# Destination pass of a two-layer graph network: SP begins five of a block's eight window loads, ACT three

## Chip, cores and metric

One NeuronCore of one Trainium2 chip. The metric is the device time of one execution in microseconds. Before the change it is 1642.04 us, the median of three runs (1640.85 to 1642.48). TensorE does the matrix products, VectorE (DVE) the elementwise work and the running sums, ScalarE (ACT) activations and copies, GpSimd (POOL) the gathers by index. SyncE (SP) computes nothing; it and ACT start the ordinary DMA transfers from their own instruction queues (SPq and ACTq in the profile).

## What is computed

100000 nodes with 64 features, 50000 edges sorted by destination. The reference, cut to what matters:

```python
h = relu(layernorm(x))
seg_sum  = segment_sum(edge_attr, src);  seg_max = segment_max(edge_attr, src)
seg_mean = seg_sum / max(cnt, 1)
x = x + (relu([seg_sum, seg_max, seg_mean, u] @ W1 + b1) @ W2 + b2)
h = relu(layernorm(x))
agg = segment_sum(h[src], dst)
x = x + relu(agg @ W.T + b)
```

## The kernel before, in words

The kernel has two passes. The source pass (to about 1000 us, with a sort ahead of it) makes the first layer and writes the node table to HBM. The destination pass (from about 900 us, when its first gathers can start) makes the second. The change touches the destination pass alone.

Edges are worked in 98 blocks of 512 (`BLOCKS`), nodes in 98 blocks of 1024 (`STEP`). Every engine runs an unrolled loop over an iteration number `n`, in which each step works on a block some iterations back: `DST_TAKE` 2, `DST_CONV` 3, `DST_UP` 4, `DST_REC` 5, `DST_WIN` 9, `DST_HOT` 11, `DST_EXP` 12, `DST_ADD` 13, `DST_PUT` 15. The order on each engine is the order of the program; between engines there are semaphores.

- POOL (L589) gathers the 512 node rows of an edge block with four indirect DMAs. It runs ahead by a ring of eight buffers and then waits until ACT has normalised the block that held the buffer (`h_ok`).
- DVE takes the moments of the rows, ACT the deviation (L751), and ACT normalises in four steps (L759), which releases POOL's buffer.
- TensorE transposes (L1480), ACT copies (`take_turned`, L767), TensorE multiplies with the weights (`conv`, L1488). ACT and DVE split the result into three bf16 parts (L700, L705, L706 on ACT; L1134, L1138 on DVE), and ACT stores the block's 512 records, 392 bytes each, to HBM (`store_rec`, L712).
- For a block of 1024 nodes the edges are found as eight windows of 112 consecutive records, one for each 128 nodes. Each window is one DMA from a row number that is computed on the chip: a register load from `start_row` (L380 on SP, L673 on ACT) reads the row numbers, and each DMA takes two register instructions and the issue itself. SP begins the first four (`windows`, L392), ACT the last four (`upper_windows`, L680). Both first wait until the record block two ahead is stored (L384, L677) and until TensorE has freed the window buffer, which is one of four (L386, L678).
- DVE waits for all eight loads (`relative`, L1144), makes one-hot matrices (L1160), and TensorE expands the windows to nodes with 24 products (`expand`, L1443). DVE adds the dense rows of `x` (L1182).
- SP loads and stores the dense rows, 512 KB for a pair of blocks each way (L402, L406), in every second iteration, behind its window loads.

ACT's iteration ends with the window loads, so the next iteration's normalise stands directly behind them:

```python
if valid(n - DST_REC):
    store_rec(1, n - DST_REC)
if valid(n - DST_WIN):
    upper_windows(n - DST_WIN)
```

Of the kernel before, what the change touches and what calls it, by code (L numbers as in the profile page):

```python
# [30 lines left out]
PER = 8  # L31
WP = 112
CONST = (125, 122)
AHEAD = 2
REC = 98
KEY = 96
GROUPS = 800
# [15 lines left out]
WRING = 4  # L53
# [3 lines left out]
DST_TAKE, DST_CONV, DST_UP, DST_REC, DST_WIN, DST_HOT, DST_EXP, DST_ADD, DST_PUT = 2, 3, 4, 5, 9, 11, 12, 13, 15  # L57
assert BLOCKS % 2 == 0 and N <= BLOCKS * STEP and PAD % STEP == 0
assert HALF_E < 2 ** LOW and LOW_TOP < 255 * 256 and PAD + HIGH_ADD < 2 ** 17
assert BT * REC <= DUMMY // P * D  # L60


def valid(n):

    return 0 <= n < BLOCKS


def build(nc, x, src, dst, edge_attr, u, W1, b1, W2, b2, W, b, out):
    T = nc.dram_tensor("node_table", [ROWS, D], F32).ap()
    rows_src = nc.dram_tensor("rows_src", [3, POS], F32).ap()  # L70
    rows_dst = nc.dram_tensor("rows_dst", [1, POS], F32).ap()
    recs = [nc.dram_tensor(f"records{s}", [(BLOCKS + 1) * BLK, REC], F32).ap() for s in range(2)]

    with ExitStack() as ctx:
        def sb(name, shape, dt=F32):
            return ctx.enter_context(nc.sbuf_tensor(name, shape, dt))
# [7 lines left out]
        def several(name, k):  # L84
            return [sem(f"{name}_{b_}") for b_ in range(k)]
# [88 lines left out]
        start_row = [sb(f"start_row{s}", [1, GROUPS], I32) for s in range(2)]  # L174
# [11 lines left out]
        hid = [sb(f"hid{b_}", [P, BLK]) for b_ in range(2)]  # L186
        rec = [sb(f"rec{b_}", [P, BT, REC]) for b_ in range(RRING)]
        win = [sb(f"win{b_}", [P, 8, REC]) for b_ in range(WRING)]
        rest = [sb(f"rest{b_}", [P, BT, D]) for b_ in range(2)]
# [70 lines left out]
        win_in = several("win_in", WRING)  # L260
# [34 lines left out]
        def words(tile):  # L295
            return tile[:, :, :].rearrange("p s w -> p (s w)").bitcast(BF16).rearrange("p (s w) -> p s w", w=2 * REC)

# [28 lines left out]

        def rec_rows(side, n, width=REC):
            return recs[side][BLK * n:BLK * (n + 1), :].rearrange("(p t) r -> p (t r)", t=BT)

        @block.sync  # L330
        def _(sp):
# [44 lines left out]
            def windows(side, m):  # L376

                g = BLOCKS * side + m
                starts = start_row[side][0:1, PER * m:PER * (m + 1) if side == 0 else PER * m + PER // 2]
                _, at = nc.values_load_multi_w_load_instructions(starts, engines=[mybir.EngineType.SP], min_val=0, max_val=E,  # L380
                                                                 skip_runtime_bounds_check_because="each start is a count of rows, lowered to its limit on the chip")
                for n in range(AHEAD + 1) if m == 0 else [min(m + AHEAD, BLOCKS - 1)]:
                    stored = BLOCKS * side + n
                    sp.wait_ge(rec_out[stored % RRING], 16 * (stored // RRING + 1))  # L384
                if g >= WRING:
                    sp.wait_ge(expanded, g - WRING + 1)  # L386
                for q in range(PER // 2):
                    if side == 0:
                        sp.dma_start(win[g % WRING][0:WP, 2 * q:2 * q + 2, :],
                                     recs[side][bass.ds(at[2 * q], 2 * WP), :].rearrange("(a p) r -> p a r", a=2)).then_inc(win_in[g % WRING], 16)  # L390
                    else:
                        sp.dma_start(win[g % WRING][0:WP, q, :], recs[side][bass.ds(at[q], WP), :]).then_inc(win_in[g % WRING], 16)  # L392

            def load_dense(side, k, table):
                if k >= 2 or side == 1:
# [16 lines left out]
            for n in range(BLOCKS + SRC_PUT + 2):  # L412
                if n == SRC_WIN:
                    sp.wait_ge(s_preset, WRING)
                    sp.wait_ge(s_tail, 64)
                    sp.wait_ge(s_start, 1)
                if valid(n - SRC_WIN):
                    windows(0, n - SRC_WIN)
                if (n - SRC_HOT) % 2 == 0 and valid(n - SRC_HOT):
                    load_dense(0, (n - SRC_HOT) // 2, x)  # L420
                if (n - SRC_PUT) % 2 == 0 and valid(n - SRC_PUT):
                    store_dense(0, (n - SRC_PUT) // 2, T)
# [69 lines left out]
        def _(pool):  # L492
# [3 lines left out]
            def link(ins):  # L496
                step[0] += 1
                ins.then_inc(s_pool, 1)
                pool.wait_ge(s_pool, step[0])
# [15 lines left out]
            link(g.tensor_copy(base_f[:, :], base_i[:, :]))  # L515
            link(g.iota(limit_i[:, :], [[BLK, GROUPS // PER], [0, PER]], base=(AHEAD + 1) * BLK - 2 * WP, channel_multiplier=0))
            link(g.tensor_copy(limit[:, :], limit_i[:, :]))
# [115 lines left out]
        def _(act):  # L633
            s = nc.scalar
# [31 lines left out]
                                        scale=share[:, BT * n + t:BT * n + t + 1])  # L666
                last.then_inc(scaled, 1)

            def upper_windows(m):

                g = BLOCKS + m
                starts = start_row[1][0:1, PER * m + PER // 2:PER * (m + 1)]
                _, at = nc.values_load_multi_w_load_instructions(starts, engines=[mybir.EngineType.Activation], min_val=0, max_val=E,  # L673
                                                                 skip_runtime_bounds_check_because="each start is a count of rows, lowered to its limit on the chip")
                for n in range(AHEAD + 1) if m == 0 else [min(m + AHEAD, BLOCKS - 1)]:
                    stored = BLOCKS + n
                    act.wait_ge(rec_out[stored % RRING], 16 * (stored // RRING + 1))  # L677
                act.wait_ge(expanded, g - WRING + 1)  # L678
                for q in range(PER // 2):
                    s.dma_start(win[g % WRING][0:WP, PER // 2 + q, :], recs[1][bass.ds(at[q], WP), :]).then_inc(win_in[g % WRING], 16)  # L680

            def load_rows(k):

# [12 lines left out]
            def upper(k):  # L696
                act.wait_ge(m_ok, k + 1)
                if k >= RRING:
                    act.wait_ge(rec_out[k % RRING], 16 * (k // RRING))
                s.copy(rec_words[k % RRING][:, :, 0:D], delta(k)).then_inc(upper_ok, 1)  # L700

            def middle(side, n):
                k = BLOCKS * side + n
                act.wait_ge(rest_ok, k + 1)
                s.copy(rec[k % RRING][:, :, KEY], rn[side][:, BT * n:BT * (n + 1)])  # L705
                s.copy(rec_words[k % RRING][:, :, D:2 * D], high_half[k % 2]).then_inc(middle_ok, 1)  # L706

            def store_rec(side, n):
                k = BLOCKS * side + n
                act.wait_ge(middle_ok, k + 1)  # L710
                act.wait_ge(lower_ok, k + 1)
                s.dma_start(rec_rows(side, n), rec[k % RRING][:, :, :].rearrange("p t r -> p (t r)")).then_inc(rec_out[k % RRING], 16)  # L712
# [36 lines left out]
            def deviation(n):  # L749
                act.wait_ge(var_ok, n + 1)  # L750
                s.activation(sd[n % 2][:, :], mv[n % 2][:, :, 1], ACT.Sqrt, bias=eps_t[:, :]).then_inc(sd_ok, 1)  # L751

            def normalize(n):
                k = BLOCKS + n
                act.wait_ge(norm_ok, n + 1)
                if n >= 2:
                    act.wait_ge(ht_ok, n - 1)
                for t in range(BT):
                    last = s.activation(hn[n % 2][:, t, :], xa[k % XRING][:, t, :], ACT.Relu,  # L759
                                        bias=nmr[n % 2][:, t:t + 1], scale=rstd[n % 2][:, t:t + 1])  # L760
                last.then_inc(h_ok, 1)

            def take_turned(n):
                act.wait_ge(ht_ok, n + 1)
                if n >= 2:
                    act.wait_ge(m_ok, BLOCKS + n - 1)
                s.copy(agg[n % 2][:, :], p_g[n % 2][:, 0:2 * P]).then_inc(hts_ok, 1)  # L767

            act.wait_ge(s_fast, 1)
            with act.If(act.value_load(fast[0:1, 0:1], min_val=0, max_val=1)):  # L770
                for n in range(BLOCKS + DST_WIN):
                    if valid(n - 1):
                        normalize(n - 1)
                    if valid(n):
                        deviation(n)
                    if valid(n - DST_TAKE):
                        take_turned(n - DST_TAKE)
                    if valid(n - DST_UP):
                        upper(BLOCKS + n - DST_UP)
                    if valid(n - DST_REC):  # L780
                        middle(1, n - DST_REC)
                    if valid(n - DST_REC):
                        store_rec(1, n - DST_REC)
                    if valid(n - DST_WIN):
                        upper_windows(n - DST_WIN)
            with act.Else():
                with s.Fori(0, BLOCKS) as n:
                    act.wait_ge(g_var, n + 1)
# [750 lines left out]
```

## Time and profile before

| | |
|---|---|
| median of three runs | 1642.04 us (1640.85 to 1642.48) |
| the profiled execution | 1640.11 us |
| its span, first to last instruction | 1638.2 us |
| busy: TensorE, DVE, ACT, POOL | 901.2, 992.7, 551.2, 850.9 us |
| DMA moved | 253.92 MB, mean 155 GB/s |

Issuing a DMA, loading a register and waiting do not count as busy, so ACT's 551.2 us leave out what it spends on starting transfers; those stand as ACTq in the chain of waits and in the timeline. "Issue" in a row of waits is time for which the profile shows no releaser. POOL counts from the first to the last instruction of a gather's issue, not until its data has landed.

### The profile page before, as it was taken

The page shows a single profiled execution, that of the slowest core. Times are in us where ns is not written, and L with a number is a line of the kernel's source. Part 1 is how long each engine was busy: PE and PEld are TensorE (multiplying, and loading weights), DVE is VectorE, ACT ScalarE, POOL GpSimd, SP SyncE. Part 2 cuts the span into 40 slices and gives each one's busy share as a digit, 9 for nine tenths or more (in the row PEclk, how much of TensorE's full clock was granted, in tenths as well). Part 3 has the DMA queues.
Part 4 walks back from the last instruction along what each step waited for, and adds up shares of the span by engine and source line. Part 5 has one row for each costly group of instructions (what it writes and reads, how often), then busy time and mean ns, then how long its engine had stood idle before and what let it go on. Part 6 is the DMA issues. An engine that isn't in the chain of part 4 may idle for free.

```text
span 1638.2 us, 28924 instructions
## 1 busy us (share of the span) xinstructions
PE 901.2 (55%) x8466; PEld 642.9 (39%) x8466; DVE 992.7 (61%) x2746; ACT 551.2 (34%) x1726; POOL 850.9 (52%) x863
## 2 busy tenths in 40 slices
PE   0120146878888888888894113454554554454553
PEld 0010023555555655555563112333333333343342
DVE  9899945677777777777784113444444444444454
ACT  0300223344444444444441223343333333333340
POOL 4733175566666666666600755555555555555400
PEclk9985556798899898989988555555555555555555
DMA  1000012677778777777787115687768776868789
GB/s 42 0 0 0 16 39 71 169 207 203 209 213 221 202 209 208 212 212 212 208 225 213 27 34 123 146 190 186 176 165 199 168 191 146 204 157 203 180 196 218
DMA packets 486482, 253.92 MB, mean 155 GB/s; under 512 B 417656, under 2 KB 449372, under 8 KB 486322
## 3 DMA queue, kind: packets, MB, share of 16 engines
q1 hardware_dynamic: 376066, 157.65, 39.1%
q10 hardware_dynamic: 85168, 75.08, 15.2%
q0 software_dynamic: 25088, 19.32, 5.9%
q8 instruction: 69, 1.13, 0.3%
q14 instruction: 91, 0.75, 0.1%
HBM read 159.45 MB, written 92.43 MB: 154 GB/s over the span
## 4 chain that ended last, share of the span: by engine, by line
ACT 20%; ACTq 19%; another core or an unknown queue 19%; issue 16%; DVE 14%; PE 8%; DMA 2%; POOL 1%; SPq 1%; DVEq 0%; POOLq 0%
ACTq L680 9%; ACT hn L759 6%; ACT xa L665 5%; ACTq L686 4%; ACTq L712 4%; ACT hid L693 3%; ACT rec L706 3%; ACTq L673 2%; DVE ka L976 2%; DVE kb L976 2%; DVE ka L977 1%; DVE kb L977 1%; ACT rec L700 1%; POOL xa L589 1%
## 5 line engine op out<-in xcount | busy, mean ns | idle before, releaser
L589 POOL DMA_INDIRECT xa<-node_table,gi x392 | 370.1, 944 | 364.1 <-ACT hn L759 160.3
L577 POOL DMA_INDIRECT xa<-in_edge_attr_dram,gi x392 | 404.8, 1033 | 265.1 <-issue 93.5
L759 ACT ACTIVATE hn<-xa,nmr,rstd 128x64 f32<-128x64 f32 x392 | 140.4, 429 | 373.0 <-issue 232.4
L1228 DVE RECIPROCAL rstd<-sd 128x4 f32<-128x4 f32 x98 | 17.5, 178 | 329.6 <-ACT sd L751 227.1
L1480 PE MATMUL p_g<-ident,hn 128*128 128x128 f32 x196 | 66.7, 442 | 166.9 <-ACT hn L759 106.8
L700 ACT CAST rec<-p_m 128x256 bf16<-128x256 f32 x164 | 60.5, 369 | 284.6 <-remote 270.2
L1125 DVE TENSOR_TENSOR_SCAN feats<-c_rows,feats,p_g 64x512 f32<-64x512 f32 x97 | 122.9, 1267 | 18.7 <-remote 13.5
L693 ACT ACTIVATE hid<-p_z,bias_z 128x512 f32<-128x512 f32 x98 | 113.1, 1154 | 47.6 <-issue 15.3
L1420 PE MATMUL p_z<-feats,w_s 96*128 96x512 f32 x196 | 126.2, 731 | 3.1 <-issue 3.1
L1127 DVE TENSOR_TENSOR_SCAN feats<-c_rows,feats,p_g 32x512 f32<-32x512 f32 x97 | 123.2, 1271 | 1.4
L1428 PE MATMUL p_m<-w_s,hid 128*128 128x64 f32 x784 | 123.2, 307 | 0.3 <-issue 0.3
L1428 PEld LDWEIGHTS p_m<-w_s,hid 128*128 128x128 f32 x784 | 108.4, 214 | 12.3 <-issue 1.1
L665 ACT ACTIVATE xa<-xa,share 128x32 f32<-128x32 f32 x392 | 91.7, 306 | 48.1 <-issue 48.0
L1480 PEld LDWEIGHTS p_g<-ident,hn 128*128 128x128 f32 x196 | 29.1, 203 | 195.2 <-ACT hn L759 124.0
L1134 DVE TENSOR_TENSOR rest<-p_m,rec 128x256 f32<-128x256 f32 x164 | 68.8, 420 | 60.0 <-ACT rec L700 40.7
L1488 PE MATMUL p_m<-wd,agg 128*128 128x128 f32 x264 | 81.2, 456 | 32.6 <-remote 19.2
L1443 PE MATMUL p_u<-win,oneh 128*128 128x64 bf16 x792 | 53.9, 239 | 72.0 <-issue 48.8
L1443 PE MATMUL p_t<-win,oneh 128*128 128x64 bf16 x792 | 54.9, 238 | 69.6 <-issue 49.9
L1138 DVE TENSOR_TENSOR rec<-rest 128x256 bf16<-128x256 f32 x196 | 82.2, 419 | 0.3
L1443 PE MATMUL p_z<-win,oneh 128*128 128x64 bf16 x768 | 51.3, 239 | 53.8 <-issue 37.3
L1412 PEld LDWEIGHTS p_g<-ident,xa 128*64 128x64 f32 x392 | 49.4, 128 | 79.6 <-issue 72.2
L1443 PEld LDWEIGHTS p_u<-win,oneh 128*128 128x128 bf16 x792 | 45.6, 127 | 86.2 <-issue 86.0
(277 smaller groups left out, 1872.0 us busy)
## 6 DMA issues: line engine op xcount, KB each, us to landing
records<-rec ACTq DMA_DIRECT2D x196, 196.0 KB
win<-records SPq DMA_DIRECT2D x392, 85.8 KB
node_table<-dout SPq DMA_DIRECT2D x49, 512.0 KB
din<-node_table SPq DMA_DIRECT2D x49, 512.0 KB
out_dram<-dout SPq DMA_DIRECT2D x49, 512.0 KB
din<-in_x_dram SPq DMA_DIRECT2D x48, 512.0 KB
c_rows<-rows_src ACTq DMA_DIRECT2D x141, 128.0 KB
win<-records SPq DMA_DIRECT2D x392, 42.9 KB
```

Source lines behind the costliest of these rows:

```text
L577: g.indirect_dma_start(out=xa[n % XRING][:, t, 0:FE], out_offset=None, in_=edge_attr, in_offset=bass.IndirectOffsetOnAxis(ap=gi[0][:, BT * ...
L589: g.indirect_dma_start(out=xa[k % XRING][:, t, :], out_offset=None, in_=T, in_offset=bass.IndirectOffsetOnAxis(ap=gi[1][:, BT * n + t:BT * ...
L665: last = s.activation(xa[n % XRING][:, t, FE:2 * FE], xa[n % XRING][:, t, 0:FE], ACT.Copy, scale=share[:, BT * n + t:BT * n + t + 1])
L680: s.dma_start(win[g % WRING][0:WP, PER // 2 + q, :], recs[1][bass.ds(at[q], WP), :]).then_inc(win_in[g % WRING], 16)
L693: s.activation(hid[n % 2][:, :].rearrange("p (t n) -> p n t", n=P), p_z[n % 2][:, :].rearrange("p (n t) -> p n t", t=BT), ACT.Relu, bias=b ...
L759: last = s.activation(hn[n % 2][:, t, :], xa[k % XRING][:, t, :], ACT.Relu, bias=nmr[n % 2][:, t:t + 1], scale=rstd[n % 2][:, t:t + 1])
L1125: v.tensor_tensor_scan(f[0:64, :], c[0:64, at:at + BLK], p_g[n % 2][0:64, :], first[0:64], ALU.mult, ALU.add)
L1127: v.tensor_tensor_scan(f[64:96, :], c[64:96, at:at + BLK], p_g[n % 2][0:32, :], first[64:96], ALU.min, ALU.max).then_inc(feats_ok, 1)
L1420: mm(p_z[n % 2][:, :], w1_s[:, :], feats[n % 2][:, :], start=True, stop=True).then_inc(z_ok, 1)
L1428: last = mm(p_m[n % 2][:, D * t:D * (t + 1)], hid[n % 2][:, P * t:P * (t + 1)], w2_s[:, :], start=False, stop=t == BT - 1)
L1443: last = mm(to[:, D * s:D * (s + 1)], oneh[1][m % HRING][:, s, :], win_words[k % WRING][:, s, D * w:D * (w + 1)], start=w == 0, stop=w == 2)
L1480: last = tr(p_g[n % 2][:, P * h:P * (h + 1)], hn[n % 2][:, 2 * h:2 * h + 2, :].rearrange("p t d -> p (t d)"), ident[:, :])
```

## The change

A constant `BY_ACT = 3` says how many of a block's eight window loads of the destination pass ACT begins, the last three. SP begins the first five. The register loads read as many row numbers as each has loads. The loads themselves, their order on each queue, the waits ahead of them and the semaphore on which DVE waits are as before, and the source pass keeps its form.

```diff
+BY_ACT = 3
@@ windows, on SP
-                starts = start_row[side][0:1, PER * m:PER * (m + 1) if side == 0 else PER * m + PER // 2]
+                starts = start_row[side][0:1, PER * m:PER * (m + 1) - (BY_ACT if side == 1 else 0)]
...
-                for q in range(PER // 2):
-                    if side == 0:
+                if side == 0:
+                    for q in range(PER // 2):
...
-                    else:
-                        sp.dma_start(win[g % WRING][0:WP, q, :], recs[side][bass.ds(at[q], WP), :]).then_inc(win_in[g % WRING], 16)
+                    return
+                for q in range(PER - BY_ACT):
+                    sp.dma_start(win[g % WRING][0:WP, q, :], recs[side][bass.ds(at[q], WP), :]).then_inc(win_in[g % WRING], 16)
@@ upper_windows, now last_windows, on ACT
-                starts = start_row[1][0:1, PER * m + PER // 2:PER * (m + 1)]
+                starts = start_row[1][0:1, PER * (m + 1) - BY_ACT:PER * (m + 1)]
...
-                for q in range(PER // 2):
-                    s.dma_start(win[g % WRING][0:WP, PER // 2 + q, :], recs[1][bass.ds(at[q], WP), :]).then_inc(win_in[g % WRING], 16)
+                for q in range(BY_ACT):
+                    s.dma_start(win[g % WRING][0:WP, PER - BY_ACT + q, :], recs[1][bass.ds(at[q], WP), :]).then_inc(win_in[g % WRING], 16)
```

## Rows read from the trace of the kernel before

**Rows 1.** The page's chain that ended last, shares of the span by engine.
```profile
ACT 20%; ACTq 19%; another core or an unknown queue 19%; issue 16%; DVE 14%; PE 8%; DMA 2%; POOL 1%; SPq 1%; DVEq 0%; POOLq 0%
ACTq L680 9%; ACT hn L759 6%; ACT xa L665 5%; ACTq L686 4%; ACTq L712 4%; ACT hid L693 3%; ACT rec L706 3%; ACTq L673 2%; DVE ka L976 2%; DVE kb L976 2%; DVE ka L977 1%; DVE kb L977 1%; ACT rec L700 1%; POOL xa L589 1%
```

**Rows 2.** Windows: busy us (instructions) by engine; then clock, DMA share, GB/s.
```profile
core 0: us, PE busy (x) PEld busy (x) DVE busy (x) ACT busy (x) POOL busy (x), PEclk, DMA share, GB/s
1040.00:1550.00 510.00, 252.41 (x2248) 191.52 (x2248) 237.46 (x1123) 189.48 (x668) 282.52 (x300) 0.50 0.75 179
1550.00:1590.00 40.00, 21.98 (x210) 17.32 (x210) 22.56 (x100) 18.06 (x65) 0.00 (x0) 0.50 0.84 201
```

**Rows 3.** By line: ns min/median/max; L680 from 1040, L380 before 1000, L380 after.
```profile
L680 ACTq DMA_DIRECT2D win<-records x300: 3/324/1707, 1041.3 to 1549.2; - x150
...
L380 SPq TENSOR_LOAD <-start_row x101: 134/527/2427, 266.7 to 996.5; - x101
...
L380 SPq TENSOR_LOAD <-start_row x86: 4/302/1355, 1037.2 to 1598.2; - x86
```

**Rows 4.** Timeline of ACT after POOL's last gather: start us, us, line.
```profile
1555.76 1.43 ACT L759 ACTIVATE hn<-xa,nmr,rstd 128x64 f32<-128x64 f32 x4 [3.56 <-issue]
...
1589.40 1.43 ACT L759 ACTIVATE hn<-xa,nmr,rstd 128x64 f32<-128x64 f32 x4 [2.84 <-DVE rec L1138]
```

**Rows 5.** Timeline of ACT, 1324 to 1342: one pair of blocks.
```profile
1324.75 1.43 ACT L759 ACTIVATE hn<-xa,nmr,rstd 128x64 f32<-128x64 f32 x4 [5.77 <-PE p_u L1443]
...
1328.27 1.82 ACTq L680 DMA_DIRECT2D win<-records  x4
1330.19 1.43 ACT L759 ACTIVATE hn<-xa,nmr,rstd 128x64 f32<-128x64 f32 x4 [2.90 <-issue]
...
1333.72 4.61 ACTq L680 DMA_DIRECT2D win<-records  x4
1338.43 1.43 ACT L759 ACTIVATE hn<-xa,nmr,rstd 128x64 f32<-128x64 f32 x4 [5.69 <-PE p_t L1443]
```

**Rows 6.** Timeline of POOL, 1324 to 1342: a run of eight gathers.
```profile
1326.45 0.95 POOL L589 DMA_INDIRECT xa<-node_table,gi  x1 [3.63 <-ACT hn L759]
1327.70 0.94 POOL L589 DMA_INDIRECT xa<-node_table,gi  x1 [0.30 <-issue]
...
1335.63 0.94 POOL L589 DMA_INDIRECT xa<-node_table,gi  x1 [0.30 <-issue]
1340.13 0.94 POOL L589 DMA_INDIRECT xa<-node_table,gi  x1 [3.55 <-ACT hn L759]
```

**Rows 7.** Timeline of TensorE (PE), 1324 to 1342.
```profile
1337.96 0.44 PE L1443 MATMUL p_t<-win,oneh 128*128 128x64 bf16 x5 [0.50 <-issue]
```

**Rows 8.** Waits from 1040 (POOL to 1550, others 1590): total us, times, longest.
```profile
POOL xa L589 <- ACT hn L759: 141.6, 46, 8.4
...
SPq L386 <- remote: 105.4, 24, 7.4
...
DVE rel L1144 <- DMA win<-records: 0.7, 1, 0.7
```

**Rows 9.** Timelines of SP, 1324 to 1342 and 1036 to 1100.
```profile
1324.60 7.54 SPq L392 DMA_DIRECT2D win<-records  x8
...
1052.24 12.08 SPq L392 DMA_DIRECT2D win<-records  x8
...
1065.05 0.12 SPq L406 DMA_DIRECT2D out_dram<-dout  x1
1065.75 12.16 SPq L392 DMA_DIRECT2D win<-records  x8
```

**Rows 10.** Chain of waits in order of time, 1300 to 1340: window loads on ACT.
```profile
1314.52 0.32 ACTq L680
1315.00 0.32 ACTq L680
```

**Rows 11.** Timeline of ACT, 1103 to 1123.
```profile
1109.93 1.10 ACT L759 ACTIVATE hn<-xa,nmr,rstd 128x64 f32<-128x64 f32 x3 [2.85 <-issue]
...
1117.99 0.37 ACT L767 COPY agg<-p_g 128x256 f32<-128x256 f32 x1 [6.44 <-remote]
...
1122.10 1.10 ACT L759 ACTIVATE hn<-xa,nmr,rstd 128x64 f32<-128x64 f32 x3 [3.07 <-issue]
```

More of the change, by code:

```diff
@@ L667, in scale_attr, with last_windows @@
                 last.then_inc(scaled, 1)
-            def upper_windows(m):
+            def last_windows(m):
                 g = BLOCKS + m
-                starts = start_row[1][0:1, PER * m + PER // 2:PER * (m + 1)]
+                starts = start_row[1][0:1, PER * (m + 1) - BY_ACT:PER * (m + 1)]
                 _, at = nc.values_load_multi_w_load_instructions(starts, engines=[mybir.EngineType.Activation], min_val=0, max_val=E,
@@ L784, in _ @@
                     if valid(n - DST_WIN):
-                        upper_windows(n - DST_WIN)
+                        last_windows(n - DST_WIN)
             with act.Else():
```

## The prediction, as put on record

> **What bounds the kernel now.** I began with the page's chain: ACT and its queue hold 39% of it and the largest line is ACT's own issue of window loads, L680 [rows 1]. The change touches only the destination pass, so I cut that pass into stages. GpSimd (POOL) gathers node rows during 1040 to 1550 us and has nothing left after 1550 [rows 2]. The 300 issues on L680 in the first stage are 75 blocks [rows 3], so a block takes 510 / 75 = 6.8 us there. After POOL has finished, six blocks lie between the normalise steps at 1555.76 and 1589.40 [rows 4]: 5.61 us a block, with DMA busier than before (0.84 against 0.75). So DMA does not hold the first stage, and something tied to POOL costs 1.2 us a block.
>
> Next the pair of blocks on ACT [rows 5]. The first block goes from 1324.75 to 1330.19, 5.44 us, with no wait: six small ACT steps, the record store, the register load, four window loads. The second goes from 1330.19 to 1338.43, 8.24 us, and differs in one row: the same four loads take 4.61 us in place of 1.82.
>
> Then POOL over the same time [rows 6]. It starts at 1326.45, when ACT's normalise has freed a buffer, runs eight gathers of 0.94 us at a pitch of 1.25 to 1336.57 (1335.63 + 0.94), and waits 3.55 us for the next normalise, which starts at 1338.43. TensorE is slow in the same stretch and gets back to its pace at 1337.96 [rows 7]; ACT's last load goes out then too. That is 1.4 us after POOL's last gather. So it stands at 22 of the 25 runs of eight in this stage; the other 25 blocks have a run of four of their own. The pair is therefore a loop: eight gathers 10.1, tail 1.4, what ACT still has to issue (about 0.45, one load), normalise and hand-over 1.7; together 13.6 us. POOL waits for ACT's normalise 46 times, 141.6 us [rows 8]. ACT's sequencer is a link of this loop, but it is not the whole of it.
>
> SP carries the other four loads and the two dense transfers. It waits on L386 (a window freed by TensorE) for 105.4 us in 24 places [rows 8]. This slack is uneven: the eight loads of 1324.60 take 7.54 us, those of 1052.24 take 12.08, and there SP is busy from 1052.24 to 1065.17 and starts again at 1065.75 [rows 9], 12.9 of 13.5 us.
>
> **The change part by part.** (1) One window load leaves ACT. Undisturbed, the loads start 0.48 us apart (1314.52, 1315.00 [rows 10]); that pitch holds the two register instructions and the DMA issue. (2) The register load reads three values, not four. SP's reads of eight values take 527 ns and of four 302 ns [rows 3]: 56 ns a value. ACT loses 0.48 + 0.06 = 0.54 us a block, 53 us over 98 blocks, and SP gains as much. The Trainium skill (Runtime: NRT & Kernel Launch, Instruction fetch mechanics) puts a register load at about 200 ns a register; by it the part would be 0.68 us a block and 67 us in all. The rows differ (56 ns), and the rows decide. (3) The bytes, the number of DMAs and what waits on a window (one semaphore, eight loads) stay. DVE waits on a window load once from 1040 to 1590, 0.7 us [rows 8], so nobody is near this yet. (4) No wait is added. Behind the longer SP run stand its dense load L402 and dense store L406, and the next block's loads; on ACT everything behind the loads moves up, the normalise first.
>
> What of the 0.54 us reaches the end depends on the stage; the sum is against the profiled execution, 1640.1 us (span 1638.2 and 1.9 around it).
> - Before 1040, 7 blocks: at most 3.8; the pipeline still fills, so I take two thirds: -2.5.
> - 1040 to 1550, the 25 pairs with a run of eight: the first block's 0.54 is hidden behind POOL, whose eight gathers cannot go faster. What counts is the one load left when the slow stretch ends. Bounds: 0 (ACT is held by TensorE's expand, which ends in the same moment) and 2 x 0.54. I take 0.45, nearest to the load seen after the stretch: -11.
> - The 25 single blocks: 5.4 us can fall to POOL's pitch, 4 x 1.25 = 5.0, so 0.4 each, 10 in all. Bounds 0 and -13. I take half, since a shorter pause of POOL makes the next run one of eight: -5.
> - 1550 to 1590, 7 blocks, ACT bound: 7 x 0.54 = 3.8, less a little as DMA is at 0.84: -3.5.
> - The last 9 blocks, DMA mostly full: ACT's part gains up to 2.7, and SP's last window, ahead of the last dense load, costs 0.54 at the very end: -1.5.
>
> Sum -23.5: 1616.6 us profiled. The median of the runs lies 1.9 above the profiled execution, so 1618.5 us. That takes off 0.3 of 6.8 us a block, less than half of what leaves ACT.
>
> **The rivals.**
> A, *the full saving*. If the slow stretch is a number of slow instructions and not a time, ACT has a quarter fewer of them and the second block gains 0.54 or more. All 98 blocks then give 0.54, 53 us, less 3 at the end: 1592. For it: in the slow stretch ACT's loads are what is slow [rows 5]. Against it: its end follows POOL's by a constant.
>
> B, *slower: ACT slips past the slow stretch*. The normalise of the second block now comes 2 x 0.54 = 1.08 us earlier, and the third load is out about 7.9 us after POOL's start; in the runs of eight the slow stretch reaches ACT 6.8 to 8.7 us after that start, in three of them later. If ACT gets its normalise out first, POOL gets a buffer and runs on: twelve gathers, and TensorE stays slow until POOL stops. The trace has this case: ACT normalises at 1109.93, then waits 6.44 us for TensorE at 1117.99, and the next normalise is at 1122.10, 12.2 us later [rows 11]. Price: twelve gathers 14.9, tail 1.4, the rest of ACT's block 5.3 (5.8 from 1117.99 to POOL's next gather, less 0.54): 21.6 us for three blocks against 20.4. With all 75 blocks so: +30, less 7.5 won in the other stages: about 1664. It decides from where half of the blocks go this way (7.2 against 6.6 us a block).
>
> C, *slower: SP becomes the bound*. In pairs like that of 1052.24 SP has 0.6 us left, and the two added loads with their registers need 1.08. SP's loop becomes 14.0 us against 13.5. If this state, seen in the first four pairs of the stage, becomes the rule, 37 pairs x 0.5 = +18, less 7.5: 1653. Against it: SP's 105 us of waits. The Trainium skill (DMA: Bandwidth & Descriptors, Queues, rings and completion order) says that SP has one ring on each DMA engine and that its descriptors are taken in ring order. By it the moved load also stands behind SP's dense transfers, which on ACT's ring it did not. No row shows such a delay from 1040 to 1590 but the 0.7 us above; it would add to C, not replace it.
>
> D, *the POOL stage doesn't move*. If ACT's part of the loop is covered by TensorE's slow expand, only the other stages gain, 7.5 us: 1634.5. For it: ACT's L680 and TensorE's expand leave the slow stretch together.
>
> E, *nothing arrives*: gains outside are lost to the full DMA queues: 1642.
>
> **How the numbers follow.** Forecast 0.36, A 0.17, D 0.14, E 0.09, B 0.13, C 0.11. The likeliest gives 1618.5 us, by itself 1606 to 1629. For eight in ten the range must take in part of A on one side and C on the other: 1592 to 1653. A measurement of this kernel can tell 0.2%, 3.3 us. Faster: forecast, A and most of D, 0.64; same: E and the rest of D, 0.13; slower: B and C, 0.23.
>
> **What would show it.** Right: an undisturbed block on ACT at 4.9 us, with the three loads at 1.3; runs of eight gathers with a pause of about 3.1 us; a block of 6.5 us in 1040 to 1550 and of 5.1 after POOL's end; SP's waits on L386 down by some 20 to 40 us. A shows as a slow block under 7.2 us. B shows as POOL runs of twelve and more waits of ACT's agg copy (L767) on TensorE. C shows as L386 waits near nothing and DVE rel waiting for window loads. The forecast fails if ACT is not a link of the loop at all, or if the slow stretches change their number or place with ACT's pace, which no row of before can tell.

## The result, and the profile after

The change made the kernel **slower by 0.4%**: 1642.99 us median of 42 runs (1627.99 to 1665.44) against 1635.81 us of 42 runs of the kernel before beside them (1620.33 to 1653.88); ratio 1.0042, 95% interval 1.0021 to 1.0063. The forecast was 1.4% faster. In the numbers below, a kernel's time is always read against the kernel before in the same group of runs: 1635.50 us for e1 to e4, 1640.08 for e5 to e8, 1626.74 for e9 to e11, 1629.87 for e12. The ratios and their intervals leave out the executions that lie over 1.5% above the fastest of their kernel; the medians in us do not.

The profiled execution of the kernel after took 1629.66 us (span 1627.9), 13 us under its median, and that of the kernel before 1640.11 us. So these totals must not be read as the change's time. Who waits for whom can be read, with care: there is one trace of each kernel, and single executions of one kernel differ by 2%. The lines are two further down than before (L680 is L682, L392 is L394); SP's register load L380 is L381 and its wait L386 is L387. The other kernels have shifts of their own: L394, L395 or L398 are SP's window loads, L387 or L391 its wait for a free window. The chain by engine and by line:

```profile
ACT 17%; ACTq 17%; another core or an unknown queue 16%; issue 16%; DVE 15%; SPq 9%; PE 4%; DMA 3%; POOL 1%; DVEq 0%; POOLq 0%
ACTq L682 6%; ACT hn L761 5%; SPq L394 5%; ACTq L675 5%; ACT xa L667 4%; ACTq L688 3%; ACTq L714 3%; ACT hid L695 2%; ACT rec L708 2%; DVE ka L978 2%; DVE kb L978 2%; SPq L390 2%; DVE kb L979 1%; DVE ka L979 1%
```

Two things differ from [rows 1]. SP's queue holds 9% in place of 1%. And on ACT the window loads fell from 9% to 6%, but the register load in front of them (L675, before L673) rose from 2% to 5%. The instructions that touch the list of row numbers, from 1000 us on, as ns minimum/median/maximum and first and last start, show why:

```profile
L675 ACTq TENSOR_LOAD <-start_row x96: 701/1078/2306, 999.9 to 1604.2; - x96
L381 SPq TENSOR_LOAD <-start_row x95: 4/524/2120, 999.9 to 1611.0; - x95
```

Before, ACT's load of four numbers had a median of 319 ns:

```profile
L673 ACTq TENSOR_LOAD <-start_row x96: 307/319/1037, 1004.3 to 1619.3; - x96
L380 SPq TENSOR_LOAD <-start_row x95: 4/302/1355, 1001.7 to 1621.2; - x95
```

**Three numbers take 0.76 us longer than four** (1078 - 319), and five on SP take 0.22 us longer than four (524 - 302). One block on ACT with nothing slow in it, of the kernel after:

```profile
1311.64 1.43 ACT L761 ACTIVATE hn<-xa,nmr,rstd 128x64 f32<-128x64 f32 x4 [3.69 <-issue]
...
1314.21 0.41 ACTq L714 DMA_DIRECT2D records<-rec  x1
1316.09 1.41 ACTq L682 DMA_DIRECT2D win<-records  x3
1317.60 1.43 ACT L761 ACTIVATE hn<-xa,nmr,rstd 128x64 f32<-128x64 f32 x4 [3.41 <-issue]
```

From the end of the record store (1314.62) to the first window load 1.47 us pass; the register load lies there. The block takes 1317.60 - 1311.64 = 5.96 us, and most undisturbed ones about 5.7 (1560.04 to 1565.74 is one), against 5.44 before [rows 5]. The three loads themselves do take the 1.3 to 1.4 us forecast. In the waits below `remote` is a releaser that the profile cannot name; by the kernel's text L387 waits for TensorE alone. The waits from 1040 to 1590 us, as total, times and longest:

```profile
SPq L387 <- PE p_u L1445: 1.5, 1, 1.5
SPq L387 <- remote: 0.5, 2, 0.3
...
SPq L387 <- PE p_z L1445: 0.2, 1, 0.2
```

```profile
DVE rel L1146 <- DMA win<-records: 45.1, 17, 5.0
...
DVE rel L1146 <- issue: 17.4, 9, 3.7
```

SP's waits on a free window were 105.4 us from the largest releaser alone [rows 8] and are 2.2 us in all. DVE was kept waiting by a window load only once before (0.7 us [rows 8]); now it is 17 times, 45.1 us. SP's timeline in the middle of the pass:

```profile
1305.16 9.48 SPq L394 DMA_DIRECT2D win<-records  x10
1314.66 0.43 SPq L404 DMA_DIRECT2D din<-node_table  x1
1315.14 1.70 SPq L408 DMA_DIRECT2D out_dram<-dout  x1
1317.64 13.71 SPq L394 DMA_DIRECT2D win<-records  x10
```

There is no hole left in this stretch: ten loads, two dense transfers, and 0.8 us to the next pair of blocks, which is the register load (0.52 us) and the instructions around it. Before, such a pair had eight loads in 7.54 us and a wait [rows 9]. The windows answer to [rows 2]:

```profile
1040.00:1550.00 510.00, 254.06 (x2331) 198.44 (x2332) 247.04 (x1155) 198.24 (x697) 280.16 (x296) 0.52 0.76 183
1550.00:1590.00 40.00, 20.05 (x226) 16.73 (x226) 20.64 (x73) 13.53 (x50) 0.00 (x0) 0.54 0.83 201
```

The granted clock is 0.52 and 0.54, before 0.50 in both stretches (0.50 is the 1.2 GHz level), and the DMA engines are as busy as before (0.76 and 0.83 against 0.75 and 0.84). So neither explains the loss.

### The profile page after: what moved, and what is told of

Read it like the earlier page. It is cut to its first block, busy times and chain, and to the rows that moved or that the text cites. A ratio compares the mean times of both kernels' runs of the same rounds, so it can differ in the third digit from the quotient of the medians.

```text
span 1627.9 us, 28924 instructions
## 1 busy us (share of the span) xinstructions
PE 882.9 (54%) x8466; PEld 634.6 (39%) x8466; DVE 994.8 (61%) x2746; ACT 553.1 (34%) x1726; POOL 851.1 (52%) x863
## 3 DMA queue, kind: packets, MB, share of 16 engines
q1 hardware_dynamic: 388610, 161.96, 40.3%
## 4 chain that ended last, share of the span: by engine, by line
ACT 17%; ACTq 17%; another core or an unknown queue 16%; issue 16%; DVE 15%; SPq 9%; PE 4%; DMA 3%; POOL 1%; DVEq 0%; POOLq 0%
ACTq L682 6%; ACT hn L761 5%; SPq L394 5%; ACTq L675 5%; ACT xa L667 4%; ACTq L688 3%; ACTq L714 3%; ACT hid L695 2%; ACT rec L708 2%; DVE ka L978 2%; DVE kb L978 2%; SPq L390 2%; DVE kb L979 1%; DVE ka L979 1%
## 5 line engine op out<-in xcount | busy, mean ns | idle before, releaser
L1230 DVE RECIPROCAL rstd<-sd 128x4 f32<-128x4 f32 x98 | 17.4, 177 | 256.6 <-ACT sd L753 182.0
L1422 PE MATMUL p_z<-feats,w_s 96*128 96x512 f32 x196 | 121.5, 705 | 1.9 <-issue 1.7
L1136 DVE TENSOR_TENSOR rest<-p_m,rec 128x256 f32<-128x256 f32 x164 | 68.7, 419 | 46.5 <-ACT rec L702 31.8
L1445 PE MATMUL p_t<-win,oneh 128*128 128x64 bf16 x792 | 53.8, 238 | 60.2 <-issue 39.0
L1453 PE MATMUL p_t<-win,oneh 128*128 128x64 bf16 x1764 | 71.0, 196 | 23.6 <-issue 20.5
L1453 PEld LDWEIGHTS p_t<-win,oneh 128*128 128x128 bf16 x1764 | 64.5, 100 | 42.4 <-issue 27.4
```

What stands on the lines that cost most here:

```text
L1422: mm(p_z[n % 2][:, :], w1_s[:, :], feats[n % 2][:, :], start=True, stop=True).then_inc(z_ok, 1)
L1445: last = mm(to[:, D * s:D * (s + 1)], oneh[1][m % HRING][:, s, :], win_words[k % WRING][:, s, D * w:D * (w + 1)], start=w == 0, stop=w == 2)
L1453: last = mm(to[:, (2 * q + t) * D:(2 * q + t + 1) * D], oneh[side][m % HRING][:, q, s, :], win_words[k % WRING][:, 2 * q + a, D * w:D * (w ...
```

## The experiments

The first question was which side costs: ACT's dear register load, or SP's added load. Here "dear" is the load of three numbers (1.08 us), "cheap" a load of four (0.32 us) of which the last three are used.

**e1, e2: each side alone.** e1 has ACT at three loads with the dear read and SP at four; e2 has ACT at four and SP at five.

```diff
# e1
-                for q in range(PER - BY_ACT):
+                for q in range(PER // 2):
...
# e2: BY_ACT = 4, and behind each of SP's loads of a block
+                sp.dma_start(extra[g % WRING][0:WP, :], recs[side][bass.ds(at[PER - BY_ACT], WP), :]).then_inc(win_in[g % WRING], 16)
```

> ACT begins three window loads, SP four as before the change; the eighth window load of a block is left out (what it would have brought in is stale, so those nodes' sums are wrong). Reference points: 1636 us before the change, 1643 us with it. Theory S (SP's queue became the bound, ACT's 0.54 us a block is a real gain that SP's extra work eats): clearly faster than before, 1590 to 1615 us, with SP's waits on L386 still over 80 us. Theory P (ACT that comes early slips past the slow stretch and lets GpSimd run on, which costs as much as it gives): no gain, 1630 to 1650 us, with more waits of ACT's agg copy on TensorE.

Measured: 1652.90 us against 1635.50, ratio 1.0100 (1.0048 to 1.0152), slower than either theory said. SP had time to spare (its largest waits on L387 were 46.6 and 45.6 us), so this loss is not SP's. ACT's agg copy (`take_turned`, L767 before), whose input comes from TensorE alone, waited in 18 places, 80 us, as theory P has it. This trace is of the slowest of the four executions, 1663.41 us:

```profile
ACT agg L769 <- remote: 48.0, 9, 6.3
ACT agg L769 <- PE p_g L1482: 27.6, 8, 6.0
ACT agg L769 <- issue: 4.6, 1, 4.6
```

> All eight windows are loaded as before the change (four by SP, four by ACT), and SP begins a fifth load of the same size into a spare buffer nobody reads, on the same semaphore. Theory S: SP is charged and ACT not relieved, so slower than before and at least as slow as the change, 1643 to 1660 us; SP's waits on L386 near nothing; DVE waits for window loads. Theory P: ACT's time is as before, so 1634 to 1640 us.

Measured: 1646.85 us, ratio 1.0075 (1.0047 to 1.0103), as theory S said. ACT's instructions are those of before, SP waits for no window at all, and DVE waits for the added load:

```profile
DVE rel L1148 <- DMA extra<-records: 39.2, 10, 5.0
```

So **each side by itself costs 0.8 to 1%**. The two do not add: the low ends of their intervals alone come to 0.95%, and the change, which has both, costs 0.63% at most. Why they do not is open.

**e3, e4: more and fewer loads on ACT.** e3 gives SP its fifth load only in the blocks in which no dense transfer stands behind its loads; e4 has `BY_ACT = 2`.

```diff
-BY_ACT = 3
+def by_act(m):
+    return 4 if m % 2 == 0 else 3
```

> ACT begins three loads in the blocks after which SP has no dense transfers to begin, four in the blocks after which it has. Theory S with the load on SP counted over a pair: SP gets 0.54 us a pair more in place of 1.08, ACT loses 0.54 a pair: 1622 to 1634 us, SP's waits on L386 between 20 and 80 us. Theory P: between the two kernels, 1638 to 1641 us.

Measured: 1643.25 us, ratio 1.0036 (0.9995 to 1.0077), above what both theories gave. SP's waits on L391 were 54 us, as theory S said, but the gain did not come; the interval leaves both no change and a loss open. ACT's dear read stood in half of the blocks here.

> ACT begins two of the eight loads, SP six. Theory S: SP's loop grows by another 1.08 us a pair and more in slow stretches, with nothing left to hide it: 1665 to 1710 us. Theory P: ACT's loads are over before the slow stretch begins either way, so it costs about as little as the change did, 1643 to 1655 us.

Measured: 1677.61 us, ratio 1.0270 (1.0231 to 1.0310), as theory S said. From 1040 to 1590 us:

```profile
DVE rel L1146 <- DMA win<-records: 219.9, 71, 10.3
```

One more load on SP takes another 2.3%, although ACT has one load less and its read of two numbers takes 531 ns in place of 1078. SP waits for no free window. So SP sets the pace by then, and its sixth load costs more than its fifth.

**e5, e6: the cheap read.** e5 is the change with ACT reading four numbers and using three. e6 is the same with SP left at four loads.

```diff
-                starts = start_row[1][0:1, PER * (m + 1) - BY_ACT:PER * (m + 1)]
+                starts = start_row[1][0:1, PER * m + PER // 2:PER * (m + 1)]
...
-                    ... recs[1][bass.ds(at[q], WP), :]
+                    ... recs[1][bass.ds(at[PER // 2 - BY_ACT + q], WP), :]
```

> The change as it is, but ACT's register load reads the same four row numbers as before the change (the fourth is not used); in the trace of the change its read of three takes 1.08 us at the median, that of four before it 0.32 us. Theory R (the three-value read costs ACT 0.75 us a block, more than the load that left it gave, and that is why the change did not pay): ACT's undisturbed block falls from 5.7 to 4.95 us and the time to 1612 to 1628 us, against 1636 before the change and 1643 with it. Theory S (SP's queue is the bound in the change): SP is as full as before, so 1636 to 1645 us. Theory P (early ACT slips past the slow stretch): 1640 to 1660 us, with more waits of agg on TensorE than with the change.

Measured: 1661.84 us against 1640.08, ratio 1.0141 (1.0101 to 1.0181). I had expected the cheap read to mend the change, and it made it **worse**. By its time this is nearest to theory P, but P's sign is missing: ACT's agg copy waited 5 times, 16.2 us, and in the change 10 times, 31.8 us. What shows is theory S's sign. The read is cheap, as planned, and DVE is late for windows in two of three blocks (53 times from 1040 to 1590 us):

```profile
L675 ACTq TENSOR_LOAD <-start_row x96: 305/320/1121, 1007.8 to 1634.9; - x96
```

```profile
DVE rel L1146 <- DMA win<-records: 176.5, 53, 5.6
```

SP's timeline of this run, and DVE's first step on the windows in the same stretch:

```profile
1308.31 14.22 SPq L394 DMA_DIRECT2D win<-records  x10
1322.58 0.42 SPq L404 DMA_DIRECT2D din<-node_table  x1
1323.05 1.87 SPq L408 DMA_DIRECT2D out_dram<-dout  x1
1326.27 4.08 SPq L394 DMA_DIRECT2D win<-records  x5
```

```profile
1315.37 0.18 DVE L1146 TENSOR_TENSOR rel<-win,base_f 112x16 bf16<-112x16 f32 x1 [2.42 <-DMA win<-records]
...
1323.90 0.17 DVE L1146 TENSOR_TENSOR rel<-win,base_f 112x16 bf16<-112x16 f32 x1 [5.27 <-DMA win<-records]
```

These two blocks cost SP 1326.27 - 1308.31 = 18.0 us, and the second rel step starts after the tenth load. It is one of the slow pairs: the ten loads of a pair take 7.2 to 15.2 us, 11.0 on average, and a pair 14.1, with SP waiting for no free window. In 52 of the blocks where DVE is held up by a window load, rel starts 1.4 to 1.6 us (median) after SP's last load of the block has been issued, while ACT's last went out some 10 us before. So DVE waits for SP's issues. The median is 1.6 us for blocks whose loads stand directly behind the dense transfers and 1.4 us for the others, so the delay behind those transfers that the prediction named beside rival C shows as 0.2 us.

> As e1 (ACT three loads, SP four, the eighth window left out, so those nodes' sums are wrong), with ACT's register load of four values in place of three. Here SP is not charged at all and ACT is relieved by one load of 0.48 us. e1 took 1653 us. Theory R: e1 was slow by its read of three values; this one takes 1595 to 1622 us. Theory P: ACT is still earlier than in e1 and slips more often, so 1645 us or more.

Measured: 1631.37 us, ratio 0.9949 (0.9910 to 0.9987), between the two theories, with one of eight window loads gone. ACT's block lost one load, 0.48 us, or 47 us over 98 blocks. By the ratio 8.4 us of them arrived, 18%, and the interval allows 5 to 31%. ACT's agg copy waited 12 times, 43.3 us. Between e6 and e5 lies only SP's fifth load, with the bytes that it brings and 0.22 us more of register load: 0.9949 to 1.0141, **1.9% for one load when ACT is quick**.

**e7: a dear read that nothing uses.** It was added to the kernel before:

```diff
+                nc.values_load_multi_w_load_instructions(start_row[1][0:1, PER * m + 5:PER * (m + 1)], engines=[mybir.EngineType.Activation], ...)
```

> The kernel before the change, with a read of three row numbers (used by nothing) added on ACT behind its read of four; loads as before, four and four. It measures the disputed cost by itself. Theory R: about 1.05 us more on ACT a block, nearly all of it on the path: 1636 plus 60 to 100, so 1690 to 1740 us. Theory P: ACT later is harmless where GpSimd holds the loop; 1640 to 1665 us.

Measured: 1640.26 us, ratio 1.0016 (0.9987 to 1.0044). The trace has 98 register loads on ACT, as before: the unused read was dropped when the kernel was built. So this run says nothing of the read, but it shows how near a kernel with the same instructions comes out: within 0.2%, the interval up to 0.4%.

**e8: e3 with the cheap read.**

> As e3 (ACT three loads where SP has no dense transfers behind its loads, four where it has), with ACT's register load of four values throughout. Theory R with SP near its limit: ACT gains 0.48 us a pair and SP is charged 0.7 us a pair: 1620 to 1630 us, at or below e5 if SP is what limits e5. Theory P: 1636 to 1645 us.

Measured: 1645.09 us, ratio 1.0037 (1.0003 to 1.0071); SP still had 106.5 us of waits on L391 from one releaser, DVE was late once (0.5 us), and ACT's agg copy waited once (3.0 us). ACT has 0.24 us less a block on average, neither SP nor DVE nor rival B's wait stands in the way, and there is still no gain: the time is at the upper end of theory P's. No run shows why.

**e9: the dear read in the kernel before, in use.** ACT reads the number at offset 4 and then the three at offset 5.

```diff
+                at = []
+                for a, b in ((PER // 2, PER // 2 + 1), (PER // 2 + 1, PER)):
+                    _, more = nc.values_load_multi_w_load_instructions(start_row[1][0:1, PER * m + a:PER * m + b], ...)
+                    at += list(more)
```

> The kernel before with four loads on each queue; only ACT's register load of its four row numbers is split into a load of the one at offset 4 and a load of the three at offset 5. All values are used, so neither load can be dropped. Theory R (the time of a register load hangs on how many values it takes and three are dear, 1.04 to 1.08 us in the kernel after and in the run with ACT at three loads, 0.32 for four): the trace shows two loads a block, the second near 1.05 us, the first 0.3 to 0.7; ACT's undisturbed block grows from 5.44 to 6.4 to 6.9 us and the time to between 1665 and 1720 us. Rival S (three were dear because of something else in those kernels, such as what stands ahead on the queue): the second load takes 0.3 us or less and the time grows by at most 0.5 us a block at most of the 101 blocks, to 1645 to 1680 us.

Measured: 1643.64 us against 1626.74, ratio 1.0102 (1.0062 to 1.0142). The chain in order of time, start and us, in two successive blocks:

```profile
1558.39 0.30 ACTq L674
1558.71 0.98 ACTq L674
...
1565.46 0.28 ACTq L674
1565.77 0.94 ACTq L674
```

One number 0.3 us, three numbers 0.94 to 0.98, in a kernel with four and four loads: theory R on the cost of the read stands. But its time was too high: ACT's block grew by 0.30 + 0.98 - 0.32 = 0.96 us, 94 us over 98 blocks, and **16.9 us** arrived, 18% (by the interval 11 to 25%). e6 gives the same share with the other sign, as far as its wide interval tells.

**e10, e11, e12: without POOL's indirect gathers.** What hides ACT's time should be the stretches in which POOL gathers and the other queues slow down. In these three, POOL's gathers by index are plain loads of successive rows; e10 is otherwise the kernel before, e11 the kernel after, e12 the kernel after with the cheap read (e5's).

```diff
-                    g.indirect_dma_start(
-                        out=xa[k % XRING][:, t, :], out_offset=None, in_=T,
-                        in_offset=bass.IndirectOffsetOnAxis(ap=gi[1][:, BT * n + t:BT * n + t + 1], axis=0)).then_inc(gathered[k % XRING], 16)
+                    g.dma_start(out=xa[k % XRING][:, t, :], in_=T[P * (BT * n + t) // 8:P * (BT * n + t) // 8 + P, :]).then_inc(gathered[k % XRING], 16)
```

> The kernel before, but in the destination pass each of POOL's indirect gathers of 128 table rows is a plain load of 128 successive rows (the wrong rows, the same bytes and the same semaphore). Theory P (the stretches in which SP's, ACT's and TensorE's instructions go in steps of 0.71 us come from POOL's indirect gathers): they vanish, ACT's block is near 5.5 us from 1040 us on in place of a mean of 6.84, and the time falls by some 75 blocks of 1.2 us = 90 us, to about 1540 to 1560 us. Rival Q (they come from elsewhere, as from the queues' own transfers): the steps stay, and the time falls only by what POOL's end comes sooner, to 1610 us or more.

Measured: 1495.40 us, ratio 0.9182 (0.9137 to 0.9228), 45 us below the lowest that theory P gave. ACT's normalise steps, four a block, by count and first and last start (1040 to 1430 us):

```profile
L757 ACT ACTIVATE hn<-xa,nmr,rstd x264: 423/425/441, 1043.3 to 1425.7; 128x64 f32<-128x64 f32 x132
```

That is (1425.7 - 1043.3) / (263 / 4) = 5.82 us a block against 6.8 [rows 2, 3]. The rest of the gain lies ahead of 1040 us, where 29 blocks are normalised by then and 16 in the kernel before. The slow stretches are fewer but not gone: the loads of a block took over 1.3 times what the fastest tenth of them take, on SP in 38 of 76 blocks, before in 51 of 72; on ACT in 14 of 78, before in 38 of 72. So most slow stretches are gone from ACT, and half of SP's blocks are still slow. POOL also holds its queue for less time in this run (2.11 us for four loads), so the two effects of the edit are not apart.

> The kernel after (ACT three, SP five) with the same plain loads in the place of POOL's indirect gathers. If the slow stretches go, this shows what the change does by itself, with no loss handed back and forth. Theory C (a block costs ACT 0.27 us more for its dear load of three values, SP 0.70 us more): ACT's undisturbed 5.7 us against 5.44 in the same kernel with four and four sets the end, so this is 20 to 30 us (1.3 to 1.9%) slower than its pair. Rival (the loss needs POOL's gathers, which lengthen SP's loads): both take the same within 0.5%.

Measured: 1512.75 us (1500.33 to 1517.68), ratio 0.9295 (0.9239 to 0.9351). Against e10 (1487.42 to 1496.46), on the same chip, the change costs 17.4 us, **1.2%**, a little under theory C's 20 to 30. The last normalise stands at 1454.3 us, in e10 at 1443.5, with 116 steps ahead of 1040 in each: 10.8 us in 69 blocks, 0.16 a block.

> The kernel after with plain loads in the place of POOL's indirect gathers, and ACT reads the four row numbers from offset 4 and uses the last three. Against the run before with plain loads and four and four (0.918 of the kernel before, 1495.4 us; mean block 5.87 us) this has one load less on ACT and one more on SP, with a cheap read on ACT, which is what the forecast's first step priced. Theory L (ACT sets the end there, the load was priced rightly at 0.48 us and only the dear read turned it into a loss): ACT's undisturbed block is 4.9 to 5.0 us, the time falls by 40 to 50 us less what SP's own block allows (five loads, a read of 0.52 us, 1.2 us of dense transfers: some 5.2 us), so to a ratio of 0.890 to 0.905. Rival M (the one load on SP costs by itself, with or without the gathers): SP's waits go to nothing, DVE's rel waits for the loads and the ratio is 0.915 or more.

Measured: 1465.64 us, ratio 0.8984 (0.8945 to 0.9023), inside what theory L gave; 2.2% below e10's ratio (e12 ran on another chip, so the two are compared by their ratios). So **without POOL's gathers the moved load pays, once its read is cheap**, and DVE is late for it only a little:

```profile
DVE rel L1144 <- DMA win<-records: 8.4, 6, 4.2
```

SP is near its end here too, with no wait on a free window:

```profile
1300.03 8.66 SPq L394 DMA_DIRECT2D win<-records  x10
1308.74 0.43 SPq L404 DMA_DIRECT2D din<-node_table  x1
1309.23 1.19 SPq L408 DMA_DIRECT2D out_dram<-dout  x1
1311.21 7.59 SPq L394 DMA_DIRECT2D win<-records  x10
```

The first of these pairs takes 11.2 us on SP. On average a pair takes 11.1 us here (1040 to 1430 us) and 14.1 in e5, and its ten loads 7.8 us (6.5 to 9.4) in place of 11.0. The six kernels side by side, as ratios to the kernel before:

| loads ACT/SP, ACT's read | with POOL's gathers | without |
|---|---|---|
| 4/4, cheap | 1 | 0.918 (e10) |
| 3/5, dear | 1.004 (the change) | 0.930 (e11) |
| 3/5, cheap | 1.014 (e5) | 0.898 (e12) |

## Why the prediction was wrong, point by point

**What bounds the kernel** was half right. ACT's sequencer is a link of the loop, since e6 and e9 move the time in the expected direction. The cover by POOL was seen too, but it is thicker than the sum had it: about 18% of ACT's time arrives in e6 and e9, where the sum let through 23.5 of 53 us, 44%. Without POOL's gathers by index more comes through: e12's 2.0 points below e10 are 32 us of 47.

**Step 1, one load off ACT is 0.48 us**: right. The three loads take 1.3 to 1.4 us, four took 1.82 [rows 5]. With the cheap read the fastest tenth of ACT's blocks take 4.97 us (e5) and 4.93 (e6), before 5.43, close to the 4.9 that the prediction named.

**Step 2 failed first: "56 ns a value".** It drew a line through two points of SP, eight values in 527 ns and four in 302 ns [rows 3], and read it at three. Measured medians are 1078 for three, 531 for two, 319 and 302 for four, 524 for five, 722 for six: not a line, and three the dearest. In place of 0.54 us less, ACT's block takes 0.76 - 0.48 = 0.28 us more; SP's gains 0.48 + 0.22 = 0.70 and not 0.54. The Trainium skill's figure of about 200 ns a register (Runtime: NRT & Kernel Launch, Instruction fetch mechanics) that stood beside it would have failed as well: by it three take an estimated 0.6 us, less than four (0.8), and the traces have 1.08 and 0.32.

**Step 3 failed too: "nobody is near this yet".** That bytes and semaphores stay is right, but DVE was near a late load: 0.7 us became 45.1. This is rival C, held at 0.11 and priced at 1653, 0.7% over the kernel before; 0.4% came. Its argument was right in kind (SP's loop of 0.6 us to spare needs 1.08; it needs 1.40). What spoke against it, "SP's 105 us of waits", was a sum over a pass and no slack: those waits stood at the blocks where SP was early, and say nothing of the room at those where it is late. e2 shows the cost by itself, 0.75%, with ACT unchanged.

**What costs.** Both halves of the change do, each by itself: SP's fifth load 0.75% (e2), with a quick ACT 1.9% (e6 to e5); the dear read 1% (e9, and e1 in spite of its load less). But only SP's load is left when the read is made cheap, and the loss does not go (e5). So the read alone does not account for the missed gain; SP's load costs whether the read is dear or cheap.

**The sign.** With both failed steps mended one at a time, the forecast still does not come out. With ACT's read cheap the kernel is at 1.014 (e5); with SP relieved but the read dear at 1.010 (e1); with both, and a load left out besides, at 0.995 (e6). So the gain that the forecast took as likeliest, 1.4%, was not there with POOL's gathers, whatever the read had cost: even e6's interval ends at 0.9%.

**Slips without weight.** The forecast's own terms for 1040 to 1550 us come to (11 + 5) / 75 = 0.2 us a block, not 0.3, and the chances of B and C to 0.24, not 0.23. Its reference, 1642.04 us from three runs, lay above the 1635.81 of all 42; the comparison is by ratio, so this moves nothing.

**Rival B** ("ACT slips past the slow stretch") showed in its waits: ACT's agg copy, late 3 times for 8.6 + 6.4 us from 1040 to 1430 us in the kernel before, is late 10 times for 40.3 us there in e6, where ACT is quicker. In the change itself it is late 10 times for 31.8 us from 1040 to 1590 us, before 4 times for 16.1:

```profile
ACT agg L767 <- PE p_g L1480: 9.7, 3, 6.3
ACT agg L767 <- remote: 6.4, 1, 6.4
```

```profile
ACT agg L769 <- remote: 20.4, 7, 6.1
ACT agg L769 <- PE p_g L1482: 8.2, 2, 4.4
```

So it may be one of the places where a quick ACT hands its time back. It is not the only one: e8 hardly has it and gains nothing. Its price (1664) was not reached this way: e6 has these waits and is still quicker than before. **A** (1592) is excluded by e6, and **D** (1634.5) was nearest for ACT's side alone: e6's 0.9949 is 1633.7 on the scale of 1642. **E** would have called the change of nothing; the interval 1.0021 to 1.0063 leaves it out.

**What stays open.** The two halves do not add up to the change, and e1 does not fit the share of e9: its dear read less one load makes ACT's block 0.28 us longer, 27 us over 98 blocks, and 17.4 us came, 64% and not 18%. Rival B's waits (80 us in e1, none in e9) may be the difference; no run tests it. Why the dear read makes the change better than the cheap one, 1.004 against 1.014, was not tested by itself. What is seen is that DVE waits 45.1 us for windows with the dear read and 176.5 with the cheap one, and that SP's ten loads of a pair take 10.3 us on average in the change and 11.0 in e5. A slower ACT that keeps POOL in runs of four gathers, so that SP's loads meet shorter slow stretches, would fit and is argued only. The count of runs doesn't settle it. If a pause of 0.9 us ends a run, those of eight are 25 before, 1 in the change and 17 in e5; if it takes 1.2 us, they are 26, 22 and 18. Also open is why e8 gains nothing. Why a slow stretch exists at all is not settled either: e10 ties most of ACT's to POOL's gathers or to the time for which POOL holds its queue, and half of SP's stay. No kernel that was run and does all of the work beat the kernel before.

## What to carry to other kernels

Cost a changed count by a row of that same count, or bound it by every row there is; two points give no line, and here three took longer than four. Before moving work to a queue because its waits are large, look at the slack of its tightest iterations and not at the sum: the sum can fall from 105 to 2 us with the time going up. And where a queue's instructions take longer while another engine is busy, a step moved to it costs its slow price; here SP's ten loads took 7.8 us on average without the gathers by index (e12) and 11.0 with them (e5).

## What the runs showed of the hardware

- **A register load's time is not in proportion to its values.** Medians from 1000 us on: one value 0.29 us (e9), two 0.53 (e4), three 1.08 (after), 1.05 (e1) and 1.07 (e11), four 0.30 to 0.32, five 0.52, six 0.72; eight took 0.53 in the source pass [rows 3]. Three cost the same from offset 4 of the block (e1) and offset 5 (after).
- **SP's and ACT's window loads are slower with POOL's gathers by index than with plain loads in their place.** With the gathers they take 0.90 and 0.74 us each on average in the kernel before (1040 to 1530 us, from a block's first start to its last end), against 0.71 and 0.54 without (e10). The plain loads also hold POOL's queue for less time, and which of the two does it is not shown. It is not the DMA engines' load: they are busier in e10 (0.89 against 0.75 of the time, 1040 to 1430 us):

```profile
1040.00:1430.00 390.00, 209.44 (x2008) 165.64 (x2008) 211.38 (x1002) 167.97 (x595) 130.19 (x247) 0.50 0.89 207
```

  TensorE's granted clock is 0.50 in both kernels in this stretch, so what e10 gains there does not come from the clock.
- **The same change, with the cheap read, has opposite signs with and without such gathers**: e5 is 1.4% slower than its pair, e12 2.2% faster than its own.
